# The 32-expert routing of a fused transformer kernel, rewritten on unnormalised exponentials

**Profile.** How to read it: one execution, slowest core, us unless ns; L and a number is a source line. 1 busy time by engine, 2 the same in 40 slices (tenths; PEclk the granted TensorE clock), 3 DMA queues, 4 the chain that set the end, 5 groups by cost and what they waited for, 6 DMA issues and landing times.

```text
span 325.1 us, 5340 instructions; the slowest of 8 cores (323.8 to 325.1 us)
## 1 busy us (share of the span) xinstructions
PE 282.3 (87%) x1904; PEld 222.4 (68%) x1904; DVE 208.4 (64%) x544; ACT 159.9 (49%) x335; POOL 139.2 (43%) x101
## 2 busy tenths in 40 slices
PE   1069879889989897999897999999998996899996
PEld 0024646679957785776595999997785764578885
DVE  4978968839757983243487877777786766541211
ACT  0568585325223575653851655554333754376651
POOL 2010066308320743300544998775517500079970
PEclk9999999899999999999997999999999999999999
DMA  6999957394400000000143476339056000578400
GB/s 177 233 242 294 303 200 209 125 188 115 132 2 0 0 2 0 2 2 0 51 145 92 118 212 193 103 97 299 27 183 207 0 2 0 186 234 301 153 2 16
DMA packets 13565, 39.37 MB, mean 121 GB/s; under 512 B 2603, under 2 KB 4139, under 8 KB 13323
## 3 DMA queue, kind: packets, MB, share of 16 engines
q1 hardware_dynamic: 13539, 39.04, 41.5%
HBM read 38.90 MB, written 0.13 MB: 120 GB/s over the span
## 4 chain that ended last, share of the span: by engine, by line
PE 66%; DVE 18%; DMA 5%; ACT 4%; issue 3%; POOL 3%; SPq 1%; DVEq 0%
PE ps L1044 16%; PE ps L1058 10%; PE ps L1318 7%; DMA big<-in_w2T 5%; PE ps L1334 4%; PE ps L1158 3%; PE ps L856 3%; PE ps L1201 2%; PE ps L1191 2%; PE ps L1177 2%; PE ps L1240 2%; PE ps L1135 1%; PE ps L885 1%; ACT big L785 1%; PE ps L1327 1%
## 5 line engine op out<-in xcount | busy, mean ns | idle before, releaser
L458 POOL TENSOR_TENSOR rounded<-raw,rounded 128x768 fp32r<-128x768 f32 (+1 forms) x43 | 74.1, 1737 | 57.9 <-ACT rounded L534 51.4
L1044 PE MATMUL ps<-x_hi,rounded 128*128 128x256 f32 x312 | 53.6, 296 | 1.3 <-POOL rounded L458 0.7
L1044 PEld LDWEIGHTS ps<-x_hi,rounded 128*128 128x128 f32 x312 | 44.6, 199 | 2.1 <-POOL rounded L458 1.0
L534 ACT CAST rounded<-raw 128x768 fp32r<-128x768 f32 (+1 forms) x43 | 33.3, 794 | 14.7 <-PE ps L1058 14.5
L667 ACT ACTIVATE small<-ps 128x256 f32<-128x256 f32 x43 | 16.5, 384 | 36.9 <-PE ps L1044 30.3
L856 PE MATMUL ps<-zero,ident 128*128 128x512 bf16 x138 | 33.8, 395 | 0.0
L1044 PE MATMUL ps<-x_lo,rounded 128*128 128x256 f32 x156 | 32.4, 290 | 0.1
L1058 PE MATMUL ps<-rounded,h_hi 128*128 128x256 f32 x172 | 29.1, 292 | 2.7 <-DVE h_hi L1787 2.7
L1058 PEld LDWEIGHTS ps<-rounded,h_hi 128*128 128x128 f32 x172 | 24.0, 195 | 3.9 <-DVE h_hi L1787 2.3
L451 POOL TENSOR_TENSOR rstd<-rtmp,neghalf 128x2 f32<-128x2 f32 (+1 forms) x5 | 4.0, 804 | 50.7 <-DVE rtmp L1374 27.1
L1044 PEld LDWEIGHTS ps<-x_lo,rounded 128*128 128x128 f32 x156 | 25.3, 199 | 0.3 <-DVE x_lo L1444 0.3
(11 more groups left out here) (322 smaller groups left out, 616.7 us busy)
## 6 DMA issues: line engine op xcount, KB each, us to landing
raw<-in_moe_w SPq DMA_DIRECT2D x35, 384.0 KB, 3.5
big<-in_moe_w SPq DMA_DIRECT2D x10, 768.0 KB, 8.4
raw<-in_moe_w SPq DMA_DIRECT2D x6, 768.0 KB, 7.3
big<-in_Wo SPq DMA_DIRECT2D x1, 2048.0 KB, 13.3
raw<-in_moe_w SPq DMA_DIRECT2D x8, 256.0 KB, 2.7
big<-in_WuqT SPq DMA_DIRECT2D x1, 768.0 KB, 12.9
big<-in_w1T SPq DMA_DIRECT2D x1, 704.0 KB, 7.6
big<-in_w3T SPq DMA_DIRECT2D x1, 704.0 KB, 10.7
```

What stands on the lines that cost most here:

```text
L458: G.tensor_tensor(w_lo[n % SPLIT][:, 0:width], raw[:, n % RAW, 0:width], w_hi[n % SPLIT][:, 0:width].bitcast(F32), ALU.subtract).then_inc( ...
L534: A.copy(w_hi[n % SPLIT][:, 0:width], raw[:, n % RAW, 0:width]).then_inc(sem("w_hi_made"), 1)
L1044: ins = pe.matmul(ps[:, c % GU, j * T:(j + 1) * T], w[j][:, k, :], v[:, k, :], start=(i == 0), stop=(name != "moe3" and i == len(passes) - 1))
```

**Timings so far.**

| | us |
|---|---|
| time, median of 3 runs | 330.18 (329.07 to 330.23) |
| the profiled execution's own time | 327.13 |
| its span, slowest of 8 cores | 325.1 (323.8 to 325.1) |
| PE busy | 282.3 (87%) |
| DVE busy | 208.4 (64%) |
| ACT busy | 159.9 (49%) |
| POOL busy | 139.2 (43%) |

**Task.**

```python
def _L2_ffn_ref(hidden_states, gate_weight, gate_up_proj, down_proj):
    NUM_EXPERTS, TOP_K, THRESHOLD, HIDDEN, INTER = 32, 8, 0.8, 256, 96
    x = hidden_states.reshape(-1, H)
    logits = x @ gate_weight.T
    probs = jax.nn.softmax(logits.astype(jnp.float32), axis=-1).astype(logits.dtype)
    top_vals, top_idx = jax.lax.top_k(probs, TOP_K)
    renorm = top_vals / jnp.clip(jnp.sum(top_vals, axis=-1, keepdims=True), 1e-12)
    cum = jnp.cumsum(renorm, axis=-1)
    num_keep = jnp.minimum(jnp.sum((cum < THRESHOLD).astype(jnp.int32), axis=-1) + 1, TOP_K)
    active = jnp.arange(TOP_K)[None, :] < num_keep[:, None]
    rw = top_vals * active.astype(top_vals.dtype)
    rw = rw / jnp.clip(jnp.sum(rw, axis=-1, keepdims=True), 1e-12)
    combine = jnp.sum(jax.nn.one_hot(top_idx, NUM_EXPERTS, dtype=rw.dtype) * rw[..., None], axis=1)
    # then, per expert: gu = x @ w_gu.T; g, u = split(gu); h = silu(g) * u; out += h @ w_d.T * ce[:, None]
```

**Modification.** For `moe2` ScalarE writes the exponentials straight into `logit`, and they are never divided by their sum. The running sum of the eight largest of both tiles is one scan over 16 elements, in which a factor of 0 in `tiles_apart` restarts it at each tile. The threshold is 0.8 of the sum of the eight, compared with the running sum. Entries that are not picked become 2.0, which matches nothing; the picked ones are replaced by 0, and the difference of before and after gives the weights. The number of filler products ahead of the transpose goes from 10 to 1.

```diff
--- before.py
+++ after.py
@@ -111,7 +111,7 @@
 SEEDED = {n: i for i, n in enumerate(("moe1", "moe2", "moe4"))}
 LOGITS_BANK = {"moe1": 7, "moe2": 4, "moe4": 7}
 IDLE = {"ffn0": (5, 25), "moe1": (1, 6), "attn2": (3, 13), "moe2": (3, 13), "moe3": (3, 13), "attn3": (3, 18),
-        "moe4": (3, 10), "attn1": (1, 8), "hidden gates": (5, 5), "hidden rows": (5, 3), "hidden turned": (5, 3), "first scores": (0, 11), "routing": (6, 10)}
+        "moe4": (3, 10), "attn1": (1, 8), "hidden gates": (5, 5), "hidden rows": (5, 3), "hidden turned": (5, 3), "first scores": (0, 11), "routing": (6, 1)}
 ROUTED = {n: i for i, n in enumerate(("moe1", "moe2", "moe4"))}
 
 
@@ -271,6 +271,7 @@
         owners1 = sb("owners1", [P, MOES["moe1"]["E"], REST1], BF16)
         cw_parts = sb("cw_parts", [P, NT, P], BF16)
         cw_rest = sb("cw_rest", [P, NT, 32])
+        tiles_apart = sb("tiles_apart", [P, NT, 8])
         cwT, cwT3 = sb("cwT", [P, T], BF16), sb("cwT3", [P, T], BF16)
 
 
@@ -651,7 +652,8 @@
 
             def route_exp(name, E_, n=NT):
                 act.wait_ge(sem("shifted"), ROUTED[name] + 1)
-                A.activation(prob[:, 0:n, 0:E_], prob[:, 0:n, 0:E_], ACT.Exp).then_inc(sem("exp_ready"), 1)
+                to = logit if name == "moe2" else prob
+                A.activation(to[:, 0:n, 0:E_], prob[:, 0:n, 0:E_], ACT.Exp).then_inc(sem("exp_ready"), 1)
 
             def moe_silu(name, stop=None):
 
@@ -1674,8 +1676,9 @@
 
             def normed_cw(name, E_, n):
 
-                ch.do(V.tensor_tensor(cw[:, 0:n, 0:E_], cw[:, 0:n, 0:E_], prob[:, 0:n, 0:E_], ALU.mult))
-                ch.sync()
+                if name != "moe2":
+                    ch.do(V.tensor_tensor(cw[:, 0:n, 0:E_], cw[:, 0:n, 0:E_], prob[:, 0:n, 0:E_], ALU.mult))
+                    ch.sync()
                 ch.do(V.tensor_reduce(rt[:, 0:n], cw[:, 0:n, 0:E_], AX.X, ALU.add))
                 ch.sync()
                 ch.do(V.tensor_scalar(rt[:, 0:n], rt[:, 0:n], 1e-12, None, ALU.max))
@@ -1725,45 +1728,36 @@
 
                 E_ = 32
                 ch.do(V.memset(logit[:, :, E_:E_ + 8], 2.0))
+                ch.do(V.memset(tiles_apart[:, :, :], 1.0))
+                ch.sync()
+                ch.do(V.memset(tiles_apart[:, :, 0:1], 0.0))
                 lg = logits_in_bank(name, E_, NT)
                 ch.do(V.tensor_reduce(rt[:, :], lg, AX.X, ALU.max))
                 ch.sync()
                 V.tensor_tensor(prob[:, :, :], lg, rt[:, :].unsqueeze(2).to_broadcast([P, NT, E_]), ALU.subtract
                                 ).then_inc(sem("shifted"), 1)
                 dve.wait_ge(sem("exp_ready"), ROUTED[name] + 1)
-                ch.do(V.tensor_reduce(rt[:, :], prob[:, :, :], AX.X, ALU.add))
-                ch.sync()
-                ch.do(V.reciprocal(rt2[:, :], rt[:, :]))
-                ch.sync()
-                ch.do(V.tensor_tensor(logit[:, :, 0:E_], prob[:, :, :], rt2[:, :].unsqueeze(2).to_broadcast([P, NT, E_]),
-                                      ALU.mult))
-                ch.sync()
                 for t in range(NT):
                     ch.do(V.max(top[:, t, :], logit[:, t, 0:E_]))
-                ch.do(V.tensor_copy(prob[:, :, :], logit[:, :, 0:E_]))
                 ch.sync()
                 ch.do(V.tensor_reduce(rt[:, :], top[:, :, :], AX.X, ALU.add))
-                ch.sync()
-                ch.do(V.tensor_scalar(rt[:, :], rt[:, :], 1e-12, None, ALU.max))
-                ch.sync()
-                ch.do(V.reciprocal(rt2[:, :], rt[:, :]))
-                ch.sync()
-                ch.do(V.tensor_tensor(cum8[:, :, :], top[:, :, :], rt2[:, :].unsqueeze(2).to_broadcast([P, NT, 8]), ALU.mult))
-                ch.sync()
-                for j in range(1, 8):
-                    ch.do(V.tensor_tensor(cum8[:, :, j:j + 1], cum8[:, :, j:j + 1], cum8[:, :, j - 1:j], ALU.add))
-                    ch.sync()
-
-                ch.do(V.memset(act8[:, :, 0:1], 1.0))
-                ch.do(V.tensor_scalar(act8[:, :, 1:8], cum8[:, :, 0:7], 0.8, None, ALU.is_lt))
-                ch.sync()
-                ch.do(V.tensor_tensor(pick[:, :, :], top[:, :, :], act8[:, :, :], ALU.mult))
-                ch.sync()
-                ch.do(V.tensor_scalar(act8[:, :, :], act8[:, :, :], -2.0, 2.0, ALU.mult, ALU.add))
-                ch.sync()
-                ch.do(V.tensor_tensor(pick[:, :, :], pick[:, :, :], act8[:, :, :], ALU.add))
-                ch.sync()
-                picked(E_, E_ + 8, -1.0, NT)
+                ch.do(V.tensor_tensor_scan(cum8[:, :, :].rearrange("p t j -> p (t j)"),
+                                           tiles_apart[:, :, :].rearrange("p t j -> p (t j)"),
+                                           top[:, :, :].rearrange("p t j -> p (t j)"), 0.0, ALU.mult, ALU.add))
+                ch.sync()
+                ch.do(V.tensor_scalar(rt2[:, :], rt[:, :], 1e-12, 0.8, ALU.max, ALU.mult))
+                ch.do(V.tensor_copy(pick[:, :, 0:1], top[:, :, 0:1]))
+                ch.sync()
+                ch.do(V.tensor_tensor(act8[:, :, 1:8], cum8[:, :, 0:7], rt2[:, :].unsqueeze(2).to_broadcast([P, NT, 7]),
+                                      ALU.is_ge))
+                ch.sync()
+                ch.do(V.scalar_tensor_tensor(pick[:, :, 1:8], act8[:, :, 1:8], 2.0, top[:, :, 1:8], ALU.mult, ALU.max))
+                ch.sync()
+                for t in range(NT):
+                    ch.do(V.match_replace(left[:, t, 0:E_ + 8], pick[:, t, :], logit[:, t, 0:E_ + 8], 0.0))
+                ch.sync()
+                ch.do(V.tensor_tensor(cw[:, :, 0:E_], logit[:, :, 0:E_], left[:, :, 0:E_], ALU.subtract))
+                ch.sync()
                 normed_cw(name, E_, NT)
 
             def moe_hidden(name):
```

More of the change, by code:

```diff
@@ L1733, in route_threshold @@
                 dve.wait_ge(sem("exp_ready"), ROUTED[name] + 1)
-                ch.do(V.tensor_reduce(rt[:, :], prob[:, :, :], AX.X, ALU.add))
+                for t in range(NT):
+                    ch.do(V.max(top[:, t, :], logit[:, t, 0:E_]))
                 ch.sync()
-                ch.do(V.reciprocal(rt2[:, :], rt[:, :]))
+                ch.do(V.tensor_reduce(rt[:, :], top[:, :, :], AX.X, ALU.add))
+                ch.do(V.tensor_tensor_scan(cum8[:, :, :].rearrange("p t j -> p (t j)"),
+                                           tiles_apart[:, :, :].rearrange("p t j -> p (t j)"),
+                                           top[:, :, :].rearrange("p t j -> p (t j)"), 0.0, ALU.mult, ALU.add))
@@ L1740, in route_threshold @@
+                ch.sync()
+                ch.do(V.scalar_tensor_tensor(pick[:, :, 1:8], act8[:, :, 1:8], 2.0, top[:, :, 1:8], ALU.mult, ALU.max))
                 ch.sync()
                 for t in range(NT):
-                    ch.do(V.max(top[:, t, :], logit[:, t, 0:E_]))
-                ch.do(V.tensor_copy(prob[:, :, :], logit[:, :, 0:E_]))
+                    ch.do(V.match_replace(left[:, t, 0:E_ + 8], pick[:, t, :], logit[:, t, 0:E_ + 8], 0.0))
                 ch.sync()
-                ch.do(V.tensor_reduce(rt[:, :], top[:, :, :], AX.X, ALU.add))
+                ch.do(V.tensor_tensor(cw[:, :, 0:E_], logit[:, :, 0:E_], left[:, :, 0:E_], ALU.subtract))
```

**Effect.** Faster: a run takes 1.3% less time than it did.

The changed kernel takes 325.38 us (median of 4 runs, 324.69 to 325.81) beside 330.21 us for the kernel before in the same session. The ratio is 0.9866, 95% interval 0.9824 to 0.9908: 4.4 us less, with 3.0 to 5.8 us in the interval. The profiled execution took 324.69 us; its slowest core (core 7) spans 322.9 us.

The account below looks back on a forecast made before the run. VectorE's routing sequence was taken to set the end where the change acts; 330.2 less 2.9 us for earlier weights and 0.6 us for the half clock gave 326.7 us, range 325.0 to 328.8.

Parts of the forecast that it names:

- VectorE's sequence set the end: At the routing: the experts' weights, ready only at 172.50 us, let GpSimd start chunk 4's low part; TensorE's products resume at 174.43.
- the ten fillers hid a wait: TensorE ahead of the weights: fillers run from 169.21 to 171.54 us, end before the weights come and cost nothing.
- the fillers would stand in the way of an earlier result: TensorE at the routing: cutting nine fillers removes work that would stand in the way once the weights come earlier.
- The size of the shortening: VectorE's routing sequence: 4.0 us of instructions removed, 1.3 given back by the held scan; weights about 2.9 us earlier.
- The clock: TensorE after the gap: half clock for some 3.6 us costs up to 1.8 us; may vanish or shorten, counted 0.6 us.
- The way to the other side: TensorE without nine fillers: 3 us more half clock, or longer holds, about 330.8 us; within 0.5% 0.12, slower 0.02.
- all behind the block simply shifts: Behind the gap: the rest is a long run of products that should simply shift; no further gain counted.

**Why the prediction was right, and where its sizes were off.**

**The main cause.** VectorE's routing sequence became 3.06 us shorter, from 10.01 to 6.95 us between the first router product and the weights of the experts. These weights release GpSimd, which makes the low part of chunk 4, the last thing that TensorE's products of that chunk wait for; so the products resume 3.06 us earlier (11.94 to 8.88 us behind the router). The cut of the fillers from ten to one is what lets TensorE use the earlier weights at once. A further 0.67 us came because the half clock behind the gap in TensorE's work disappeared. Together the block takes 3.73 us less, and the mean span over all cores and timed executions fell by as much: 325.22 to 321.44 us, 3.78 us (two sessions, in which the kernel before took 329.89 and 330.21 us).

**That VectorE's sequence set the end, and that the ten fillers hid a wait.** Right. With the old routing and one filler instead of ten the products resumed at the same 11.94 us, and the time was the same (ratio 0.9997, interval 0.9966 to 1.0028).

**That the fillers would stand in the way of an earlier result.** Right. With the new routing and all ten fillers the weights were ready just as early, but TensorE was busy with fillers for another 2 us; the block took 1.87 us more than in the changed kernel, and the kernel 327.40 us. The cut of the fillers pays only together with the new routing: alone it is worth nothing that can be measured, the new routing alone 0.8% (interval 0.5 to 1.1%), both 1.3% (0.9 to 1.8%).

**The size of the shortening.** The prediction took 4.0 us of instructions off VectorE's sequence, gave back 1.3 us because the new scan would be held by GpSimd, and went on with 2.9 us, though 4.0 less 1.3 is 2.7. Measured were 3.06 us, and each part came near. The scan, an instruction with two operands in SBUF (the on-chip memory), took 1.43 us and ended 0.05 us after GpSimd's low parts. With chunk 3's low part moved behind the weights, so that GpSimd was idle at that moment, the scan took 0.18 us and the weights were ready at 5.70 us. So the instructions removed are worth 10.01 - 5.70 = 4.3 us (predicted 4.0), and the hold gives back 1.25 us (predicted 1.3). Before, the product that normalised the exponentials took 1.42 us for 64 elements, where others of the same shape took 0.22, and ended 0.08 us after GpSimd's low parts; no run freed GpSimd there, but by the same pattern the change did not remove this wait, it moved it to the scan. The Trainium skill, page "SBUF — State Buffer", section "Who interferes with whom", says that a VectorE instruction with two SBUF inputs contends with a GpSimd instruction that reads SBUF, and calls the ports that they share "an exclusive lock". By that rule the hold lasts until GpSimd's instruction ends, and the traces agree: 1.43 us with GpSimd busy, 0.18 us without.

**The clock.** The prediction counted 0.6 us for a half-clock stretch that costs up to 1.8 us by itself and that "may vanish or shorten". It vanished on all eight cores, and gave 0.67 us. That the two numbers meet is partly luck: the 0.6 was a third of the full cost, for a drop that might stay; the 0.67 is the whole of a drop that went, and that costs less than was thought. Four fillers more in the old kernel, which close the gap from the other side (2.89 to 2.05 us between the fillers and the large products), gave the same 0.67 us in this block with the resumption unmoved; that shows the gap as the cause. Why it cost so little is seen in the kernel before, on a core with the drop (core 1, first fence, products resumed at 174.43) and on the one core without it (core 3, second fence):

```profile
179.14 0.40 PE L1058 MATMUL ps<-rounded,h_lo 128*128 128x256 f32 x2
...
180.25 0.72 PE L1044 MATMUL ps<-x_hi,rounded 128*128 128x256 f32 x4
```

```profile
175.02 0.75 PE L1044 MATMUL ps<-x_hi,rounded 128*128 128x256 f32 x4 [0.74 <-POOL rounded L458]
...
178.21 0.40 PE L1058 MATMUL ps<-rounded,h_lo 128*128 128x256 f32 x2
179.16 0.74 PE L1058 MATMUL ps<-rounded,h_hi 128*128 128x256 f32 x4 [0.55 <-DVE h_hi L1787]
...
180.18 0.72 PE L1044 MATMUL ps<-x_hi,rounded 128*128 128x256 f32 x4
```

The product in the first row of the first fence comes 4.71 us behind the resumption with the drop, and the same one 3.19 us behind it without: TensorE is 1.52 us behind. But at full clock it has caught up with VectorE and must wait for its hidden rows, and at the next chunk's products the two cores are only 0.66 us apart (5.82 and 5.16 us). So 0.86 of the 1.52 us are absorbed. All cores of the changed kernel have this wait of about 0.5 us; of the kernel before, only the one that kept its clock. The Trainium skill, page "TensorE: Matmul & The Clock Gate", section "HAM oscillation — how this bites in real kernels", describes the same pattern, a burst of products that starts at the half clock because of the wait ahead of it. These traces agree, with 2.89 us between fillers and large products before (clock 0.50 on seven of eight cores, the fall within 0.7 us of the resumption) and 1.78 us now (1.00 on all).

**The way to the other side.** The prediction's strongest case for no gain was that without nine fillers the half clock would come as early, last longer and cost 3 us more. In the changed kernel it did not come at all. With the old routing and one filler it came on all eight cores, lasted twice as long on two of them and cost these 0.6 to 0.8 us more, and the others nothing.

**What was too small.** The prediction forecast 3.5 us (2.9 + 0.6); the block itself gave 3.73 us (3.06 + 0.67). The medians moved by 4.8, the ratio by 4.4 (3.0 to 5.8). That all behind the block simply shifts holds for the mean span, which fell by 3.78 us. But the time is that of the slowest of eight cores, and most cores have half-clock stretches elsewhere (around 30, 63, 73 and 270 us) that differ from core to core and from execution to execution. The slowest core was 2.65 us above the mean core before (24 executions) and 2.06 us in the changed kernel (4 executions). Whether that 0.6 us is an effect of the change or of few executions is open. With fourteen fillers in the old kernel the mean span, too, fell by 0.7 us more than the block explains; there the mean granted clock shows fewer half-clock stretches elsewhere, and why they are fewer no run shows.

**What to carry to other kernels.**

Fillers that end before a wait does are free, and cutting them alone brings nothing; when the thing waited for comes earlier they become the obstacle, so their number has to be set again with every change of that wait. Where the wait stays, more of them can pay: in the kernel before, fourteen instead of ten left a shorter gap, the clock held, and the kernel gained 0.5% (interval 0.2 to 0.8%). When an instruction takes six times as long as others of its shape and ends with an instruction of GpSimd, replacing it removes only its own share: here the next instruction with two operands in SBUF took over the hold. Before crediting a clock stretch with its full loss, ask which engine TensorE would wait for at full speed; here that took 0.86 of 1.52 us.

**What the runs showed of the hardware that was not expected.**

The spans of the cores rise with the number of half-clock stretches, which the mean granted clock counts (in the profiled executions a core at 0.995 has one of 3.4 us, a core at 0.989 two). In the changed kernel cores at 1.0, 0.995, 0.989 and 0.984 spanned 319.2, 320.9, 322.4 and 323.7 us on average (32 spans); in the kernel before, cores at 0.995, 0.989, 0.984, 0.979 and 0.974 spanned 323.5, 324.5, 325.6, 327.6 and 328.9 us (192 spans). That is 1.0 to 2.0 us for a stretch, more than the 0.67 us that one costs in this block. With eight cores the slowest one sets the time, so a kernel pays for the unluckiest core. A scan over 16 elements of fp32, undisturbed, costs 0.18 us, about as much as a single one of the seven additions that it replaces (0.16 us, and 0.19 us with the step to the next).
